# Cross-attention and a mixture of experts: value matmuls in groups of eight units, with one-off jobs moved to suit

## The diff under test

Value matmuls are issued for eight units at a time, after the scores of every eighth unit. The transposes of the second half's rows of maxima go to step 8 in every batch (they were at 6 but for the first). The fourth batch's key projections go to steps 10, 14 and 18 of the second batch, and its value projections to steps 13, 17 and 24 of the third. Of the chain that finishes the first two batches, the transpose of the heads goes to step 6 and the projection to step 10 of the third batch; VectorE's normalising of the tokens is tied to the projection's step and moves from step 15 to 13.

```diff
-    GROUP = 6
+    GROUP = 8
...
-    ROW_STEPS = {(0, 1): (0, 8), (1, 0): (0, 20), (1, 1): (1, 6), (2, 0): (1, 20), (2, 1): (2, 6),
-                 (3, 0): (2, 20), (3, 1): (3, 6)}
-    KEY_STEPS = {0: (11, 14, 18), 1: (9, 13, 17)}
-    VALUE_STEPS = {1: (2, 5, 24), 2: (11, 15, 24)}
-    ACC_STEP, HEADS_STEP, PROJECT_STEP, TOKENS_STEP = 3, 8, 12, 23
+    ROW_STEPS = {(0, 1): (0, 8), (1, 0): (0, 20), (1, 1): (1, 8), (2, 0): (1, 20), (2, 1): (2, 8),
+                 (3, 0): (2, 20), (3, 1): (3, 8)}
+    KEY_STEPS = {0: (11, 14, 18), 1: (10, 14, 18)}
+    VALUE_STEPS = {1: (2, 5, 24), 2: (13, 17, 24)}
+    ACC_STEP, HEADS_STEP, PROJECT_STEP, TOKENS_STEP = 3, 6, 10, 23
```

## The computation

```python
h = layernorm(x)                                  # x: 32 x 56 x 128
q = (h @ Wq + bq), k = (ctx @ Wk + bk), v = (ctx @ Wv + bv)   # ctx: 32 x 1500 x 96, 16 heads of 8
attn = softmax(q k^T * 8 ** -0.5)                 # per head, 56 x 1500
x = x + tanh(g_xattn[0]) * (attn v @ Wo + bo)
h = layernorm(x)
g = top-2 of 8 of softmax(h @ Wg + bg), normalised
x = x + tanh(g_ffn[0]) * sum_e g_e * (gelu(h @ W1_e + b1_e) @ W2_e + b2_e)   # hidden 512
```

## Where the time went without the edit

| what | value |
|---|---|
| median of 3 runs | 135.97 us (135.72 to 136.48) |
| profiled execution | 135.95 us; its span on the slowest core 134.2 us |
| TensorE (PE) busy | 127.1 us, 95% |
| VectorE (DVE) busy | 83.9 us, 63% |
| ScalarE (ACT) busy | 82.4 us, 61% |
| GpSimd (POOL) busy | 55.7 us, 42% |
| granted TensorE clock | 1.000 on every core |

### One profiled run, no edit

One profiled execution on the slowest core, in us unless ns is written; L12 is line 12 of the kernel. 1 busy time (PEld: TensorE's weight loads), 2 busy tenths in 40 slices (PEclk: granted clock), 3 DMA queues, 4 the chain that ended last, 5 costly groups with the idle time before them and its releaser, 6 DMA issues.

```text
span 134.2 us, 3770 instructions; the slowest of 8 cores (133.0 to 134.2 us)
## 1 busy us (share of the span) xinstructions
PE 127.1 (95%) x1498; PEld 109.8 (82%) x1498; DVE 83.9 (63%) x189; ACT 82.4 (61%) x173; POOL 55.7 (42%) x74
## 2 busy tenths in 40 slices
PE   6879999999999999999999999999999999999980
PEld 3238869887888888888989898889998999999980
DVE  5645995987866639577378597465633365595440
ACT  3375455968759689787578486595574970368000
POOL 5249979878959815999800020022000002400000
PEclk9999999999999999999999999999999999999999
DMA  3985499999980999201999999960000000000000
GB/s 112 185 233 131 107 176 224 229 227 231 223 192 19 200 222 205 64 5 30 199 231 205 226 250 277 319 219 1 5 0 5 0 0 5 0 20 0 0 0 22
DMA packets 5344, 16.77 MB, mean 125 GB/s; under 512 B 1231, under 2 KB 2476, under 8 KB 5326
## 3 DMA queue, kind: packets, MB, share of 16 engines
q1 hardware_dynamic: 5038, 16.25, 52.1%
q10 hardware_dynamic: 288, 0.27, 0.6%
HBM read 7.15 MB, written 0.11 MB: 54 GB/s over the span
## 4 chain that ended last, share of the span: by engine, by line
PE 89%; DVE 6%; issue 1%; POOL 1%; POOLq 0%
PE scores_ps L1091 16%; PE prep_ps L1034 16%; PE pv_ps L1104 15%; PE prep_ps L1190 11%; PE prep_ps L1174 6%; PE scores_ps L1174 5%; PE misc_ps L1055 5%; PE misc_ps L1044 2%; PE scores_ps L1055 2%; DVE keys L902 2%; PE scores_ps L1007 2%; DVE part_max L755 1%; PE pv_ps L1055 1%; PE misc_ps L1013 1%; PE misc_ps L1016 1%
## 5 line engine op out<-in xcount | busy, mean ns | idle before, releaser
L755 DVE TENSOR_REDUCE part_max<-prep_ps 128x1 f32<-128x500 f32 x84 | 52.6, 673 | 20.6 <-PE prep_ps L1034 20.2
L704 ACT ACTIVATE prob_all<-scores_ps 125x448 f32<-125x448 f32 x96 | 46.3, 553 | 11.0 <-PE scores_ps L1091 10.7
L1091 PE MATMUL scores_ps<-q_quad,keys 97*125 97x224 f32 x192 | 36.6, 281 | 0.2
L1034 PE MATMUL prep_ps<-key_h,q_h 128*128 128x500 f32 x84 | 35.6, 433 | 0.7 <-DVE q_h L917 0.4
L1091 PEld LDWEIGHTS scores_ps<-q_quad,keys 97*125 97x125 f32 x192 | 32.3, 187 | 4.3 <-issue 1.2
L1104 PE MATMUL pv_ps<-prob_all,val_gelu 125*17 125x112 f32 x768 | 21.5, 260 | 0.0
L1034 PEld LDWEIGHTS prep_ps<-key_h,q_h 128*128 128x128 f32 x84 | 15.7, 191 | 4.2 <-issue 1.9
L1104 PEld LDWEIGHTS pv_ps<-prob_all,val_gelu 125*17 125x17 f32 x768 | 17.5, 97 | 1.8
L539 POOL TENSOR_TENSOR key_l<-key_full,key_h 128x500 fp32r<-128x500 f32 x12 | 15.1, 1258 | 1.7 <-ACT key_full L631 1.0
L476 POOL TENSOR_TENSOR var_eps<-mean_var,ln_eps_c 112x1 f32<-112x1 f32 (+1 forms) x3 | 0.6, 192 | 33.7 <-DVE mean_var L745 33.7
L527 POOL TENSOR_TENSOR key_h<-key_full,zero 128x500 fp32r<-128x500 f32 x9 | 9.2, 1021 | 2.9 <-ACT key_full L631 2.9
(11 more groups left out here) (121 smaller groups left out, 163.6 us busy)
## 6 DMA issues: line engine op xcount, KB each, us to landing
keys<-key_h SPq DMA_DIRECT2D x28, 187.5 KB, 4.3
w<-W_dram SPq DMA_DIRECT2D x8, 512.0 KB, 10.6
keys<-key_l SPq DMA_DIRECT2D x14, 187.5 KB, 4.4
ctx_gelu<-ctxT_dram SPq DMA_DIRECT2D x3, 562.5 KB, 7.2
ctx_gelu<-ctxT_dram SPq DMA_DIRECT2D x3, 187.5 KB, 4.2
keys<-key_h SPq DMA_DIRECT2D x4, 125.0 KB, 2.3
keys<-key_h SPq DMA_DIRECT2D x4, 62.5 KB, 2.7
keys<-key_l SPq DMA_DIRECT2D x2, 125.0 KB, 2.3
```

The costliest lines, as they stand in the source:

```text
L704: nc.scalar.activation(prob_of(u), scores_ps[0:KP, u % BANKS, 0:HALF], ACT.Exp, scale=SCALE).then_inc(exp_done, 1)
L755: nc.vector.reduce_max(part_max[:, m, g:g + 1], max_bank(b, i)[:, 0:CK], AX_X).then_inc(max_reduced, 1)
L1034: mm(max_bank(b, i)[:, 0:CK], q_h[b % 2][:].rearrange("p h q -> p (h q)")[:, m * P:(m + 1) * P], key_h[b % 2][:, GT * g:GT * g + GT], star ...
L1091: last = mm(scores_ps[0:KP, u % BANKS, (g % 2) * QN:(g % 2 + 1) * QN], keys[0:KS, b % 2, g, t], q_quad[b % 2][0:KS, g], start=True, stop=True)
```

## Timing with the edit

New time over old: 1.0048, so close to no change.

| | before | changed |
|---|---|---|
| median of 20 executions each | 135.68 us | 136.50 us |
| ratio | | 1.0048, interval 1.0027 to 1.0070 |
| profiled execution | 135.95 us, spans 133.0 to 134.2 us | 135.65 us, spans 132.8 to 133.8 us |
| first score to last value matmul | 83.02 us (cores 83.01 to 83.05) | 83.06 us (83.03 to 83.09) |
| last value matmul to the end | 26.8 us on seven cores, 28.1 us on one | 26.8 us on all eight |

The changed kernel is slower, by half a per cent, where 135.05 us was forecast. The quotient of the two medians is 1.006. Its own profiled execution hides that: it is the shortest of its 20.

A forecast was written before the change was run, and what follows sets the result against it. The matrix engine was taken to bound the changed stretch. Saved turns of 1.4 us less 0.6 us of losses, partly overlapped, gave about 0.9 us off 135.97: 135.05 us, between 134.3 and 135.9.

The forecast's parts named there:

- The step on turns: TensorE between score and value work: a turn costs 0.3 to 0.4 us, so four fewer give 1.2 to 1.6 us.
- The step on the first group: First batch: VectorE reduces at 0.61 us against 0.45 a step; two more steps ahead cost up to 0.3 us.
- The step on the exponentials of the last batch: Last batch: scores go at 0.43 us a unit, not 0.22; one more ahead of the group costs about 0.2 us.
- The step on the heads: Heads transpose moves ahead of a group that covered the normalising, which ends at 69.00: costs an estimated 0.1 us.
- the sum: Whole kernel: 1.4 - 0.6 = 0.8 us, some losses overlapped, so about 0.9 us off 135.97.
- the strongest way to the other side: ScalarE and VectorE lag in a dozen long runs with copies, 0.2 us each, ending at 136.9 us; slower 0.09.

## Afterwards

### Why the prediction of 135.05 us was wrong

**The outcome.** The changed kernel took 136.50 us against 135.68, ratio 1.0048; in a second measurement the ratio was 1.0026, with an interval that includes 1 (0.9992 to 1.0060). The forecast counted from 135.97 us, the median of three executions; over 20 the kernel before took 135.68. The forecast gain of about 0.9 us in the attention units came to nothing: they take 83.06 us, against 83.02. The rest, and the main cause of the measured slowdown, lies behind them. It is the last store of the output, which on one core in five of the changed kernel meets an instruction fetch and then lands about 1.25 us late. Over the executions whose cores were recorded:

| | before | changed |
|---|---|---|
| cores above 134.1 us | 12 of 488 (2%) | 50 of 256 (20%) |
| executions with such a core | 12 of 61 | 27 of 32 |
| median of the executions without one | 135.63 us | 135.74 us |
| median of those with one | 136.93 us | 136.51 us |

The time is that of the slowest of eight cores, so a mishap of one core in five is in nearly every execution. Without it the two kernels are 0.1 us apart, by five executions of the changed kernel. On the traced core of the changed kernel that was long, the store landed 3.0 us after its issue and not 1.6, its last packets behind a fetch of 16 KB that took 1.34 us; five of 56 traced cores (of these two kernels and three variants between them) had a late store, exactly those five had the fetch 25.3 to 25.5 us after the last value matmul, and on each the late packets started within 0.05 us of its end. That it holds one DMA engine is inferred from their number, eight of 128 with 16 engines. With the last expert's addition left out for half of the tokens, which makes the store 0.9 us earlier and leaves TensorE's program untouched, 3 of 88 cores were long and the kernel took 134.93 us. Three of the twelve long cores of the kernel before and one of the changed kernel's 50 had a granted clock of 0.987 and may be long for that instead. The 0.995 of the traced long core of the changed kernel is no cause: its clock fell only after its last matmul.

The Trainium skill, in "Runtime: NRT & Kernel Launch", section "Instruction fetch mechanics", says that instructions come in blocks of 16 KiB, by a DMA queue of the sequencer's own, while the page before executes, and that the cost is mostly hidden. The size agrees with the records here (16384 bytes a packet); hidden it was in the middle, where the attention units of all traced cores of one kernel agree within 0.08 us, and not at the end. The Trainium skill, in "DMA: Bandwidth & Descriptors", section "Queues, rings and completion order", says that an engine takes turns between its queues a whole packet at a time. The late packets agree: they wait for one fetch to finish.

Why the fetch falls into that stretch ten times as often after the change is open. The number of matmuls is the same, their order isn't; the last fetch starts at one of a few distances from the last value matmul (mostly 22.3 us, else 19.7, 20.6, 21.4, 22.8, 23.1, 25.4 or 28 us), and no run varied what picks one. That it was groups or moves is undecided: groups of eight alone had 8 long cores of 96 and the moved jobs alone 6 of 96 (more than 1.3 us above their own shortest, as 134.1 us is for the others), the changed kernel with one key group moved back 25 of 96.

**The step on turns** said that a group costs 0.3 to 0.4 us beside its work, so four fewer give 1.2 to 1.6 us. It was right, at the lower bound: eight units take 2.31 us from score to score, six take 1.92, which leaves 0.30 us a turn and 1.2 us in all.

**The step on the first group** priced two more steps ahead of it at up to 0.3 us, since VectorE reduces a maximum in 0.61 us and a step offers one in 0.45. Right: these two steps took 0.65 and 0.52 us, 0.27 us over. What it left out is that in the same batch a wait of about 0.33 us went away: step 11, where TensorE waited for VectorE's reductions behind the placing of a row, took 1.35 us and not 1.68. So the first batch kept its saving, 20.77 us against 21.17.

**The step on the exponentials of the last batch** priced one more unit at their pace at 0.2 us. Right in kind, but less than half of what that batch lost: with the turn saved 0.3 us less were due, and it took 0.22 us more, so 0.52 us were lost. With groups of eight and no job moved the batch took as long as before, so the longer runs took back the 0.3 us of the turn. The other 0.22 us are the row of the second half, which moved from step 6 to 8. With groups of eight and the row left at 6, where TensorE waits for exponentials anyway, the row made that step 0.17 us longer (0.61 against 0.44); at 8 it costs 0.39 (2.43 against 2.04). The last batch took 19.24 us the one way and 19.46 the other. This row's move the prediction did not price.

**The step on the heads** priced their earlier transpose at 0.1 us. The mechanism was right and the size was off: with the transpose in it step 6 of the third batch takes 0.71 us, where the step that held it before took 0.47, so it cost 0.24 us, not 0.1. The normalising ends at 69.43 us in this trace, and the transpose starts at 69.57.

**The step that failed within the attention units** is the sum: "1.4 - 0.6 = 0.8 us, with some of these losses overlapped". The losses, net of the 0.33 us that step 11 gave back, were 1.2 us: 0.27 in the first batch, 0.52 in the last, 0.24 for the heads, and two that were missing from the sum, 0.27 in the second batch and 0.24 in the third. In the second, the key group at step 18 held the row at step 20 for 0.27 us, 0.89 us against 0.62. In the third, the value group at 17 and the row at 20 left ScalarE no pause before the next batch, and the step ahead of it grew from 0.72 to 0.96 us. The chain of the changed kernel shows it: from 81.0 to 84.2 us is the one stretch in the attention units where it leaves TensorE for ScalarE. Its end:

```profile
82.94 0.32 ACT q_quad L639
83.26 0.29 issue
83.55 0.56 ACT prob_all L704
84.11 0.14 issue
84.24 0.45 PE scores_ps L1091 x2
```

This is what the prediction held to be the strongest way to the other side: ScalarE falls behind in runs that also hold key or row copies. As a mechanism it took back a large part of the gain (0.3 us in the last batch, 0.27 in the second, 0.24 in the third); as a price, 0.2 us in each of a dozen runs, it was too dear. It isn't one wait that can be taken away. With the key group put back to step 17 the row was on time and the attention units took 83.02 us: the 0.27 us came back three steps later, when the first score of the next batch waited 0.34 us for an exponential behind the row copy.

**The two halves of the change** can't be priced one by one. Groups of eight with the old steps took 83.90 us for the attention units, the moved jobs with groups of six 83.67, both together 83.06. With groups of eight and the old steps a row stood in the middle of a run and waited 0.48 us for ScalarE to read the shared bank; behind a group it doesn't. With groups of six and the new steps the third batch's row had no group ahead of it and waited 0.18 us for the copy of the heads.

**The step that failed outright**, and that turned no gain into a loss, is one that the prediction did not have: it took the program behind the attention units as unchanged, since its code is. Its TensorE part is: 24.4 us from the last value matmul to the last matmul in both. The store behind it was not: it was late on 20% of the cores and not 2%, which is worth 0.4 to 0.8 us in the median by the two measurements.

### What to carry to other kernels

A group of work on the bounding engine that costs a fixed turn also gives the other engines time to catch up; longer groups save turns and lengthen the runs in which they fall behind, so price both, batch by batch, and look for every job that stood behind a group. When the time is the slowest of several cores, read the spans of all cores over many executions and not the one profiled: a rare event of one core is a common event of the kernel. And a last small store can lose more than a tuned inner loop gains: here about 1.25 us on a core, where four turns are 1.2.

### What the runs showed of the hardware

An instruction fetch of 16 KB is one packet and takes 0.9 to 2.0 us by its records. Where it starts 0.5 to 0.7 us after the store of 56 KB is issued, eight of the store's 128 packets start only at its end, and the store, which needs 1.6 us from issue to landing, takes 2.8 to 3.0. Going from score to value matmuls and back costs TensorE 0.30 us beside the work. The attention units, 83 us of work on five engines, repeat within 0.08 us from core to core and from run to run of one kernel, whereas their start differs by 1.1 us between cores; a stall in them would show at once.
